# Output stage of a cross-attention and feed-forward layer: row mixing and row means as TensorE products

**Profile.** One profiled execution on the slowest core, in us unless ns is written; L12 is line 12 of the kernel. 1 busy time (PEld: TensorE's weight loads), 2 busy tenths in 40 slices (PEclk: granted clock), 3 DMA queues, 4 the chain that ended last, 5 costly groups with the idle time before them and its releaser, 6 DMA issues.

```text
span 407.9 us, 7908 instructions
## 1 busy us (share of the span) xinstructions
PE 357.1 (88%) x2975; PEld 277.9 (68%) x2976; DVE 264.9 (65%) x522; ACT 179.2 (44%) x384; POOL 117.0 (29%) x123
## 2 busy tenths in 40 slices
PE   1999989999999999999999998899998979966441
PEld 0687876789788699788799888799635535343220
DVE  1767888209996428998347889663554446128996
ACT  1375555621665421655431656412321211139892
POOL 1221532252423032423031523420000100007874
PEclk9999999999999999999999999999999989995555
DMA  7964040000020000020000030546900000101333
GB/s 220 327 159 118 2 177 2 2 0 2 2 74 0 2 1 0 0 72 0 0 0 2 2 104 2 231 182 215 412 4 0 2 0 0 42 2 32 91 95 105
DMA packets 6850, 27.36 MB, mean 67 GB/s; under 512 B 1190, under 2 KB 1318, under 8 KB 5278
## 3 DMA queue, kind: packets, MB, share of 16 engines
q1 hardware_dynamic: 6814, 26.90, 19.5%
HBM read 23.58 MB, written 3.28 MB: 66 GB/s over the span
## 4 chain that ended last, share of the span: by engine, by line
PE 56%; DVE 18%; ACT 12%; issue 9%; POOL 3%; DVEq 0%; DMA 0%; ACTq 0%; POOLq 0%
PE ps_mm L487 34%; PE ps_heads L886 4%; PE ps_heads L910 4%; PE ps_heads L621 3%; DVE kv_arena L1482 2%; DVE probs_t L1480 2%; DVE probs_t L1490 2%; PE ps_mm L858 2%; ACT kv_arena L1085 2%; ACT c_arena L1317 2%; ACT kv_arena L1042 2%; PE ps_pv L635 2%; ACT kv_arena L1076 2%; DVE kv_arena L1839 2%; PE ps_heads L607 1%
## 5 line engine op out<-in xcount | busy, mean ns | idle before, releaser
L1900 POOL TENSOR_TENSOR kv_arena<-kv_arena,probs_t 100x720 f32<-100x720 f32 x32 | 45.6, 1426 | 76.8 <-DVE probs_t L1495 75.6
L1076 ACT ACTIVATE kv_arena<-kv_arena 100x720 f32<-100x720 f32 x32 | 25.6, 801 | 62.1 <-DVE kv_arena L1482 62.1
L487 PE MATMUL ps_mm<-c_arena,wkv_arena 128*128 128x360 f32 x128 | 43.1, 475 | 0.0
L1868 POOL TENSOR_TENSOR ctx_l<-c_arena,ctx_h 128x384 fp32r<-128x384 f32 (+5 forms) x24 | 16.0, 694 | 56.4 <-ACT ctx_h L1053 56.4
L1480 DVE TENSOR_REDUCE probs_t<-ps_heads 100x8 f32<-100x720 f32 x32 | 28.9, 902 | 3.7 <-PE ps_heads L607 3.6
L1490 DVE TENSOR_REDUCE probs_t<-kv_arena 100x8 f32<-100x720 f32 x32 | 28.7, 896 | 4.0 <-ACT kv_arena L1076 4.0
L487 PEld LDWEIGHTS ps_mm<-c_arena,wkv_arena 128*128 128x128 f32 x128 | 23.1, 192 | 11.1 <-issue 1.2
L1482 DVE TENSOR_TENSOR kv_arena<-ps_heads,probs_t 100x720 f32<-100x720 f32 x32 | 29.1, 908 | 1.1
L1503 DVE SCALAR_TENSOR_TENSOR t_arena<-t_arena,ps_mm 128x400 f32<-128x400 f32 x16 | 9.1, 570 | 30.2 <-PE ps_mm L487 30.2
L621 PE MATMUL ps_heads<-ident,kv_arena 100*90 100x100 f32 x256 | 27.4, 249 | 0.8 <-DVE kv_arena L1482 0.4
L1085 ACT ACTIVATE kv_arena<-ps_heads 90x800 f32<-90x800 f32 x32 | 26.5, 829 | 3.0 <-PE ps_heads L621 2.9
(11 more groups left out here) (197 smaller groups left out, 869.8 us busy)
## 6 DMA issues: line engine op xcount, KB each, us to landing
w_arena<-in_d SPq DMA_DIRECT2D x2, 2048.0 KB, 8.0
kv_arena<-in_d SPq DMA_DIRECT2D x2, 2048.0 KB, 11.0
out<-kv_arena SPq DMA_DIRECT2D x16, 200.0 KB
c_arena<-in_ctx_tail SPq DMA_DIRECT2D x4, 720.0 KB, 5.0
x<-in_x SPq DMA_DIRECT2D x1, 2400.0 KB
wkv_arena<-in_wk SPq DMA_DIRECT2D x1, 1024.0 KB, 5.4
a_arena<-in_wq SPq DMA_DIRECT2D x1, 1024.0 KB, 10.2
stage<-in_wv SPq DMA_DIRECT2D x1, 1024.0 KB, 10.1
```

The costliest lines, as they stand in the source:

```text
L487: mm = pe.matmul(ps_mm[bank][0:rows, 0:cols], lhs, rhs, start=(n == 0), stop=(n == len(mats) - 1))
L1076: act.activation(w, w, ACT.Exp, scale=SCALE).then_inc(raised, 1)
L1868: s = pool.tensor_tensor(low, raw, high.bitcast(F32), ALU.subtract)
L1900: pool.tensor_tensor(w, w, inv, ALU.mult).then_inc(divided, 1)
```

**Old kernel.**

- median time: 409.42 us
- profiled execution, its time: 409.76 us
- its span: 407.9 us
- TensorE busy: 357.1 us (88%)
- VectorE busy: 264.9 us (65%)
- ScalarE busy: 179.2 us (44%)
- GpSimd busy: 117.0 us (29%)
- output stage, first turn starts: 366.83 us
- output stage, turn of the last row starts: 398.23 us, 1.06 us long
- last instruction of VectorE: 404.06 us, 0.75 us long

**Computes.**

```python
def _L0_ffn_ref(x, ...):                     # x is the layer norm of x1
    x_norm = layer_norm(x, in_gamma, in_beta)
    thought = x_norm[:, -1, :] @ agg_w + agg_b
    for _ in range(4):
        t = layer_norm(thought, pn_gamma, pn_beta)
        t = gelu(t @ d1_w + d1_b)
        thought = thought + (t @ d2_w + d2_b)
    broadcast = (thought @ bc_w + bc_b)[:, None, :]
    gate = sigmoid(x @ gate_w + gate_b)
    out = x + gate * broadcast
    return layer_norm(out, out_gamma, out_beta)
# x1: (16, 100, 512) f32, after attention
x = x1 + _L0_ffn_ref(_layernorm(x1), ...)
```

**Modification.** TensorE adds the row of x1 times its root itself: its lhs is a 100 x 100 diagonal matrix of roots, its rhs the row, accumulated in the bank onto the turned lifts. It also makes the row means: each lift tile times a column of 1/512, plus the diagonal times the row mean of x1, into one column of another bank. GpSimd makes the diagonals during the steps ahead of the stage. VectorE keeps the negation of the mean, scaling and finishing, and takes the step from squares to variance over from ScalarE.

```diff
--- before.py
+++ after.py
@@ -146,8 +146,8 @@
         th_mv = sb("th_mv", [B, 2])
         th_var = sb("th_var", [B, 1])
         th_rstd = sb("th_rstd", [B, 1])
-        o_sum, o_minus, o_squares, o_var, o_rstd = (
-            sb(n, [L, GB]) for n in ("o_sum", "o_minus", "o_squares", "o_var", "o_rstd"))
+        o_minus, o_squares, o_var, o_rstd = (sb(n, [L, GB]) for n in ("o_minus", "o_squares", "o_var", "o_rstd"))
+        over_d = sb("over_d", [P, 1])
 
         wk = wkv_arena[:, 0:KD * D].rearrange("p (k n) -> p k n", k=KD)
         wg_raw, _ = (o_arena[:, i * KD * D:(i + 1) * KD * D].rearrange("p (k n) -> p k n", k=KD) for i in range(2))
@@ -205,6 +205,7 @@
         d2_rows = stage[0:B, 3, :]
 
         gamma_row, beta_row = (w_arena[0:L, i * D:(i + 1) * D] for i in range(2))
+        diag = wkv_arena[0:L, 2 * KD * D:2 * KD * D + B * L].rearrange("p (b n) -> p b n", b=B)
         lift = c_arena[:, 0:GB * KD * L].rearrange("p (s k n) -> p s k n", s=GB, k=KD)
         final = kv_arena[0:L, GB * D:2 * GB * D].rearrange("p (s n) -> p s n", s=GB)
         squares = kv_arena[0:L, 2 * GB * D:3 * GB * D].rearrange("p (s n) -> p s n", s=GB)
@@ -220,6 +221,7 @@
 
         hid_bank = [ps_pt[:, 0, :], ps_pv]
         open_bank = [ps_tr, ps_pv, ps_pt[:, 0, :], ps_pt[:, 1, :]]
+        mean_bank = [ps_pv, ps_s[:, 0, :], ps_s[:, 1, :], ps_pt[:, 1, :]]
         back_bank = [ps_mm[0], ps_mm[1], ps_tr, ps_pt[:, 0, :]]
 
 
@@ -271,9 +273,10 @@
              "hid_ready", "down_done", "down_kept"))
         bc_done, bc_ready = sem("bc_done"), sem("bc_ready")
 
-        (lifted, back_done, o_ready, o_minus_ready, o_squares_ready, o_var_ready, o_rstd_ready,
+        diag_made, mean_done = sem("diag_made"), sem("mean_done")
+        (lifted, back_done, o_minus_ready, o_squares_ready, o_var_ready, o_rstd_ready,
          o_scaled, x_biased, out_ready, gate_raised) = (sem(n) for n in (
-             "lifted", "back_done", "o_ready", "o_minus_ready", "o_squares_ready", "o_var_ready",
+             "lifted", "back_done", "o_minus_ready", "o_squares_ready", "o_var_ready",
              "o_rstd_ready", "o_scaled", "x_biased", "out_ready", "gate_raised"))
 
         tail, full = Geometry(False), Geometry(True)
@@ -842,7 +845,7 @@
                     gate(0, m)
 
             branch(pe, tail_part, full_part)
-            pe.wait_ge(filled, 2)
+            pe.wait_ge(filled, 3)
 
 
             parts_of_gate = 3 * KD
@@ -966,17 +969,29 @@
                 pe.wait_ge(lifted, i + 1)
                 if not is_first(g):
                     pe.wait_ge(out_ready, i - GB + 1)
+                if s == 0:
+                    pe.wait_ge(diag_made, g + 1)
+                scaled = diag[:, i, :]
                 for k in range(KD):
-                    t = pe.transpose(back_bank[s][0:L, k * P:(k + 1) * P], lift[:, s, k, :], ident[:, :])
-                t.then_inc(back_done, 1)
-
-            each_out(pe, back)
+                    pe.matmul(mean_bank[s][0:L, 0:1], lift[:, s, k, :], over_d[:, :], start=(k == 0), stop=False)
+                pe.matmul(mean_bank[s][0:L, 0:1], scaled, mean1[:, i:i + 1], start=False, stop=True
+                          ).then_inc(mean_done, 1)
+                for k in range(KD):
+                    pe.matmul(back_bank[s][0:L, k * P:(k + 1) * P], lift[:, s, k, :], ident[:, :], start=(k == 0),
+                              stop=False, is_transpose=True)
+                pe.matmul(back_bank[s][0:L, :], scaled, x[:, i, :],
+                          start=False, stop=True).then_inc(back_done, 1)
+
+            pe.wait_ge(mean1_ready, NG)
+            for g in range(NG):
+                for s in range(GB):
+                    back(g, s)
 
 
         @block.scalar
         def _(act):
 
-            act.wait_ge(filled, 2)
+            act.wait_ge(filled, 3)
             act.activation(warm[:, 0:1], ones[:, 0:1], ACT.Exp).then_inc(warmed, 1)
 
             def split_high(name, k, values_made=None):
@@ -1323,11 +1338,9 @@
                 if not (isinstance(g, int) and i >= NG * GB - 2):
                     raise_gate(g + (s + 2) // GB, (s + 2) % GB)
                 act.wait_ge(o_minus_ready, i + 1)
+                wait_apart("act", act, back_done, i + 1)
                 act.activation(squares[:, s, :], back_bank[s][0:L, :], ACT.Square, bias=o_minus[:, s:s + 1],
                                accum_out=o_squares[:, s:s + 1]).then_inc(o_squares_ready, 1)
-                wait_apart("act", act, o_squares_ready, i + 1)
-                act.activation(o_var[:, s:s + 1], o_squares[:, s:s + 1], ACT.Copy, bias=EPS_IN, scale=1.0 / D
-                               ).then_inc(o_var_ready, 1)
 
             act.wait_ge(gate_raised, KD * NG)
             act.wait_ge(bc_ready, KD)
@@ -1812,20 +1825,19 @@
             def row_of(i):
                 return x[:, bass.ds(i, 1), :].rearrange("p a n -> p (a n)")
 
-            def mix_out(g, s):
+            def center_out(g, s):
                 i = GB * g + s
-                bank = back_bank[s][0:L, :]
-                dve.wait_ge(back_done, i + 1)
-                dve.scalar_tensor_tensor(out=bank, in0=row_of(i), scalar=rstd1[:, bass.ds(i, 1)], in1=bank,
-                                         op0=ALU.mult, op1=ALU.add, accum_out=o_sum[:, s:s + 1]).then_inc(o_ready, 1)
-                dve.wait_ge(o_ready, i + 1)
-                dve.tensor_scalar(o_minus[:, s:s + 1], o_sum[:, s:s + 1], -1.0 / D, None, ALU.mult
+                dve.wait_ge(mean_done, i + 1)
+                dve.tensor_scalar(o_minus[:, s:s + 1], mean_bank[s][0:L, 0:1], -1.0, None, ALU.mult
                                   ).then_inc(o_minus_ready, 1)
 
             def scale_out(g, s):
                 i = GB * g + s
                 bank = back_bank[s][0:L, :]
                 dve.wait_ge(o_squares_ready, i + 1)
+                dve.tensor_scalar(o_var[:, s:s + 1], o_squares[:, s:s + 1], 1.0 / D, EPS_IN, ALU.mult, ALU.add
+                                  ).then_inc(o_var_ready, 1)
+                dve.wait_ge(o_minus_ready, i + 1)
                 dve.scalar_tensor_tensor(out=bank, in0=bank, scalar=o_minus[:, s:s + 1], in1=gamma_row[:, :],
                                          op0=ALU.add, op1=ALU.mult).then_inc(o_scaled, 1)
 
@@ -1840,7 +1852,7 @@
                                          in1=row_of(i), op0=ALU.mult, op1=ALU.add).then_inc(out_ready, 1)
 
             def output(g, s):
-                mix_out(g, s)
+                center_out(g, s)
                 if not (is_first(g) and s < 1):
                     scale_out(g if s >= 1 else g - 1, (s - 1) % GB)
                 if not (is_first(g) and s < 2):
@@ -1855,9 +1867,9 @@
 
         @block.gpsimd
         def _(pool):
-            for dst, v in ((ones, 1.0), (minus_half, -0.5)):
+            for dst, v in ((ones, 1.0), (minus_half, -0.5), (over_d, 1.0 / D)):
                 pool.memset(dst[:], v).then_inc(filled, 1)
-            pool.wait_ge(filled, 2)
+            pool.wait_ge(filled, 3)
 
             def split_ctx_low(geo, i, c):
 
@@ -1942,6 +1954,7 @@
 
                 each_group(pool, body)
                 pool.wait_ge(turned, 2 * B)
+                pool.wait_ge(done["v"], tail.v_tiles * NG)
 
             def full_part():
                 pool.memset(keys, 0.0).then_inc(zeroed, 1)
@@ -1959,6 +1972,7 @@
 
                 each_group(pool, body)
                 pool.wait_ge(turned, full.group_units * NG)
+                pool.wait_ge(done["v"], full.v_tiles * NG * GB)
                 for k in range(KD):
                     split_low("fg", k)
 
@@ -1972,17 +1986,27 @@
                 pool.wait_ge(th_var_ready, i + 1)
                 pool.tensor_tensor(th_rstd[:, :], th_var[:, :], minus_half[0:B, 0:1], ALU.pow).then_inc(th_rstd_ready, 1)
 
+            def make_diag(g):
+
+                wait_apart("pool", pool, rstd1_ready, g + 1)
+                pool.tensor_tensor(diag[:, GB * g:GB * g + GB, :], ident[0:L, 0:L].unsqueeze(1).to_broadcast([L, GB, L]),
+                                   rstd1[:, GB * g:GB * g + GB].unsqueeze(2).to_broadcast([L, GB, L]), ALU.mult
+                                   ).then_inc(diag_made, 1)
+
+            pool.wait_ge(ident_loaded, 16)
             for i in range(STEPS + 1):
                 thought_rstd(i)
                 if i == 2:
                     rstd1_of(NG - 1)
+                else:
+                    make_diag(i if i < 2 else i - 1)
             pool.wait_ge(out_row_loaded, 32)
 
             def out_stage(g, s):
                 i = GB * g + s
                 row = x[:, bass.ds(i, 1), :].rearrange("p a n -> p (a n)")
 
-                wait_apart("pool", pool, o_ready, i + 1)
+                wait_apart("pool", pool, back_done, i + 1)
                 pool.tensor_tensor(row, row, beta_row[:, :], ALU.add).then_inc(x_biased, 1)
                 wait_apart("pool", pool, o_var_ready, i + 1)
                 pool.tensor_tensor(o_rstd[:, s:s + 1], o_var[:, s:s + 1], minus_half[:, 0:1],
```

**Forecast.** TensorE was to bound the output stage at 2.55 us a row: sixteen rows 41 us plus 2 for the clock, from 366.8 to near 410, then about 6: near 416, with allowance 419 us, range 412 to 442.

**After the run.** Slower: a run takes 7.7% more time than it did.

The changed kernel takes 441.75 us (median of 4 runs, 440.87 to 441.94), the kernel before 409.56 us (409.24 to 410.93, 4 runs). The ratio is 1.0775, 95% interval 1.0747 to 1.0803: slower by 32 us. The profiled execution has a span of 440.1 us against 407.9.

What follows compares the result with a forecast made beforehand.

Steps and rivals of the forecast that it cites:

- TensorE becomes the bound: Output stage: TensorE needs 2.55 us a row at 2.4 GHz or 5.1 at 1.2, both above VectorE's 2.22.
- So I expect it to return some 4 us into the stage, costing about 2 us: Output stage: TensorE's granted clock, at 0.50 before, goes back to full under full work, after about 2 us lost.
- the case that the clock never returns: Output stage: clock stays low because half of TensorE's time is weight loads; about 455 us, chance 0.15.
- the forecast's own price of a row: Output stage: TensorE's time for each row, 2.55 us at 2.4 GHz and 5.1 us at 1.2 GHz.
- The direction: Whole kernel: slower, chance 0.88; faster 0.08, within 0.5% 0.04.
- The sum of a row: Output stage, TensorE at 2.4 GHz: 1.1, 0.87 and 0.55 us, put at 2.55 us; 5.1 us at 1.2 GHz.
- the short records: Five one-column f32 mean products a row on TensorE, ten records at 0.11 us: 1.1 us at 2.4 GHz.
- The turns: Four turns a row on TensorE in the output stage: 0.55 us at 2.4 GHz, estimated as half of 1.09.
- The 512-column product: One f32 product a row on TensorE in the output stage: 0.87 us at 2.4 GHz.
- The end of the kernel: Behind the last row: square, scaling, finishing and the store take about 6 us, where 8.6 stood before.
- The rival on the other side: Output stage: short products overlap their weight loads, TensorE needs 2.0 us a row, ScalarE paces; 406 us, faster chance 0.08.

**Why the prediction was right in direction and wrong in size.**

**Main cause.** The change makes TensorE the bound of the output stage, at 4.15 us a row where VectorE had set 2.22, because TensorE runs there at 1.2 GHz to the end. The clock falls in a thin stretch just ahead of the stage, and the stage's products don't bring it back, though TensorE is busy in 65.00 of 65.00 us: ten of their records a row, those of the mean products, stream one column each. With 29 useless bf16 products in TensorE's idle stretches ahead of the stage the clock stayed at 1.00, a row took 2.14 us and the kernel 409.47 us, the same as before the change (ratio 0.9988, 0.9966 to 1.0010). The kernel before with the same 29 products took 409.99 us, ratio 1.0001, so they are worth nothing by themselves. The whole loss of 32 us is the clock level.

**TensorE becomes the bound: right.** VectorE, busy for 9.83 of 10 us in the kernel before, is busy for 22.5 of 65 us and waits for TensorE; so does ScalarE. The reason given, that a row of TensorE's work takes longer than 2.22 us at either level, holds at 1.2 GHz alone: at 2.4 GHz it takes 2.14 us and still paces, as the other engines need less (with the mean products left out ScalarE paced, at 1.74 us a row).

**"So I expect it to return some 4 us into the stage, costing about 2 us": the step that failed.** The clock never returned. I took a dip at 325 to 335 us as the model, from which the clock came back while TensorE was fully busy, and read the busy share as what the clock answers to. But in that dip TensorE streamed 32 records of 512 columns on weights of 32 columns; in the kernel before:

```profile
329.65 4.96 PE L886 MATMUL ps_heads<-w_arena,c_arena 128*32 128x512 f32 x32
```

Three runs tell busy share and columns apart. With the same five mean products made 100 columns wide, the clock fell at the entry and was back at 1.00 within 4 us; the kernel took 411.98 us. Without the mean products it came back as well; 404.15 us, one run. With 40 dense products ahead of the sixth row it came back within that burst of 5.66 us and stayed up for the remaining rows; 425.52 us, where 11 rows at 2.00 us less and 5.66 us more, 441.75 - 11 x 2.00 + 5.66, give 425.4.

I had named the case that the clock never returns and gave it 0.15; it was what happened in all four runs of the changed kernel (mean clock 0.911 to 0.915). Its reason, that half of TensorE's time is weight loads, is only near the one found: the wide kernel has the same weight loads and its clock came back. Its price was put at 455 us, outside the range of 412 to 442 us, and measured at 441.75. That 441.75 lies just inside the range is luck: the range was drawn for a clock that returns, if late, and by the forecast's own price of a row no return at all lay 13 us beyond it.

**The direction: right, but for the clock alone.** The forecast also had a row at full clock 0.33 us above the 2.22 us of the kernel before, which would have made the kernel slower at any clock. With the clock back within 4 us, as forecast, the kernel with wide means took 411.98 us and not 419; less 16 x 0.04 us for the added columns, the change as forecast would have come to some 411.3 us, an estimate, within 0.5% of the kernel before.

The Trainium skill, "TensorE: Matmul & The Clock Gate", Part 1, says that the default state is throttled and activity releases the throttle. If activity is read as the busy time of the record, this trace disagrees: 65 us at 100% busy and 0.50. In the burst and in the kernel with wide means the traces agree: the clock rose to 1.00.

**The sum of a row: too high at both levels.** I put 2.55 us at 2.4 GHz and 5.1 at 1.2 (the three terms, 1.1, 0.87 and 0.55, add up to 2.52); measured were 2.14 and 4.15. The term mis-sized is the short records: ten at 0.11 us, 1.1 us, taken from products of 16 columns with 128-column weights; they took 0.82 us at full clock (0.65 for eight and 0.17 for two), and 1.58 at 1.2 GHz. The turns took 0.46 us and not 0.55. The 512-column product was right: 0.87 forecast, 0.86 measured, and 1.71 at 1.2 GHz. The same page, under "Wait — 56ns, not 53.3ns?", states start-to-start times of N / 1.2 GHz cold and N / 2.4 GHz + 2.5 ns warm; for 512 columns that is 427 and 216 ns. The f32 product of 512 columns measured here, 1.71 and 0.86 us, is four times that at either level, so the traces agree with the ratio of the two levels.

**The end of the kernel: right.** About 6 us behind the last product instead of 8.6; 5.8 measured.

**The rival on the other side, TensorE at 2.0 us a row and 406 us:** not met. At full clock a row takes 2.14 us, and with the clock held up the change gave no gain that the runs can tell from zero (409.47 us, ratio 0.9966 to 1.0010).

**What to carry to other kernels.**

When work moves to TensorE, price it at the clock that the trace grants in that stage, and don't count on a full busy share to lift it: look at what the instructions stream. One-column products can be cheap in themselves and yet leave everything beside them at half speed; making them wider, or filling an idle stretch ahead of a long TensorE-bound stage, can be worth far more than it costs. In a stage that another engine paces a low clock is easily overlooked: in the kernel before it stood at 0.50 while VectorE was busy for 9.83 of 10 us. It becomes the bill of the first change that makes TensorE the bound.

**What the runs showed of the hardware that was not expected.**

- The granted clock can stay at either level under one and the same instruction stream: 0.50 for 65 us in the changed kernel, and 1.00 from 366 to 400 us with 29 products added ahead of the stage, TensorE 100% busy in both. A burst of 40 bf16 products, 5.66 us long, ahead of the sixth row moved it from 0.50 to 1.00 for the rest of the stage.
- Widening ten one-column records a row to 100 columns added 0.04 us to a row at full clock (2.18 us against 2.14) and took 29.8 us off the kernel (441.75 to 411.98 us).
- Records of one column follow the granted clock too: eight of them, each with a weight load of 100 columns, took 1.25 us at 0.50 and 0.65 us at 1.00.
